# The last output part through layer 3 in whole fp32 matmuls, with a W3 padded by zeros

### What is the reference?

```python
def _L3_cond_ref(x, session_ids, channel_counts, seq_lens, W_sess, b_sess, W2, b2):
    cmask = (jnp.arange(x.shape[1])[None, :] < channel_counts[:, None]).astype(x.dtype)
    xm = x * cmask[:, :, None]
    W = W_sess[session_ids]
    b = b_sess[session_ids]
    h = jnp.einsum('bct,bch->bht', xm, W) + b[:, :, None]
    h = jax.nn.gelu(h, approximate=False)
    out = jnp.einsum('bht,hs->bst', h, W2) + b2[None, :, None]
    tmask = (jnp.arange(x.shape[2])[None, :] < seq_lens[:, None]).astype(x.dtype)
    return out * tmask[:, None, :]
...
x = x + _L3_cond_ref(x, ...)
```

### Which lines change?

For part 4 only, the sums of `x3` are copied once by ScalarE to an fp32 tile (`x3whole`) and multiplied by an fp32 W3 (`w3whole`), 128 rows for each pair of batches, zero in the rows of the other pair. GELU's result is taken by W2 as it is, in fp32. The high and low halves of part 4, on ScalarE and VectorE, go; GpSimd's wait for part 4's low halves before its residual of part 2 goes too. GpSimd clears `w3whole` at the start, and ScalarE fills it beside `w3h`.

```diff
-DVE_LOW = (2, LATE)
+DVE_LOW = (2,)
...
+        w3whole = sb("w3whole", [P, 2, P], F32)
...
+        x3whole = place("x3whole", [P, T // 2], F32)
...
             nc.gpsimd.memset(tgm[:], 0.0).then_inc(s_zero, 1)
+            nc.gpsimd.memset(w3whole[:], 0.0).then_inc(s_zero, 1)
...
             gelu_low(3)
-            pool.wait_ge(s_gl_dve, 2)
             residual(2)
...
                     last.then_inc(s_w3h, 1)
+                    act.wait_ge(s_zero, 2)
+                    for h in range(2):
+                        i = 2 * (G - 1) + h
+                        nc.scalar.activation(w3whole[side(h), h, :], w3raw[side(h), i, :], ACT.Copy,
+                                             scale=live[side(h), i:i + 1]).then_inc(s_w3whole, 1)
...
-            x3_high(4)
+            act.wait_ge(s_x3, LATE + 1)
+            copy(x3whole[:], x3_sums(LATE), s_x3whole)
             gelu(3)
             gelu_high(3)
             gelu(4)
-            gelu_high(4)
...
-            x3_low(4)
             gelu_high(3)
             gelu_low(3)
             bias_and_mask(2)
-            gelu_high(4)
-            gelu_low(4, (0, 1))
             bias_and_mask(3)
...
+            def layer3_a_late():
+                pe.wait_ge(s_w3whole, 2)
+                pe.wait_ge(s_f1, before(LATE) + 1)
+                pe.wait_ge(s_x3whole, 1)
+                for h in range(2):
+                    mm(hidden(LATE, h), w3whole[:, h, :], x3whole[:], True, True).then_inc(s_hid, 1)
+
+            def layer3_b_late():
+                pe.wait_ge(d_small, 32)
+                for h in range(2):
+                    o = HID * (1 - h)
+                    pe.wait_ge(s_gelu, 2 * LATE + h + 1)
+                    last = mm(mlp_out(LATE), w2raw[:, o:o + P], graw[:, (G - 1) % 2, h, steps_of(LATE)], h == 0, h == 1)
+                last.then_inc(s_o, 1)
...
             layer3_b(2)
-            layer3_a(LATE)
+            layer3_a_late()
             layer3_b(G - 1)
-            layer3_b(LATE)
+            layer3_b_late()
```

More of the change, by code:

```diff
@@ L279, in build_program @@
         s_x3f = sem("s_x3f")
+        s_x3whole, s_w3whole = sem("s_x3whole"), sem("s_w3whole")
         s_kept_h, s_kept = sem("s_kept_h"), sem("s_kept")
@@ L1080, in layer3_b @@
                     pe.wait_ge(s_x3f, 2)
-                if n == LATE:
-                    pe.wait_ge(s_gelu, 2 * LATE)
                 g, t = PARTS[n][0], steps_of(n)
```

### Where does the old version spend its time?

How to read it: one execution, slowest core, us unless ns; L and a number is a source line. 1 busy time by engine, 2 the same in 40 slices (tenths; PEclk the granted TensorE clock), 3 DMA queues, 4 the chain that set the end, 5 groups by cost and what they waited for, 6 DMA issues and landing times.

```text
span 160.8 us, 2621 instructions; the slowest of 8 cores (158.7 to 160.8 us)
## 1 busy us (share of the span) xinstructions
PE 150.6 (94%) x830; PEld 129.3 (80%) x830; DVE 87.3 (54%) x139; ACT 72.8 (45%) x122; POOL 69.6 (43%) x63
## 2 busy tenths in 40 slices
PE   5859899999799999999999999999999999999990
PEld 4749899888588888888888888888887888888950
DVE  1886536844375666608239732152430464959882
ACT  3034684557307446079833430443533104694660
POOL 3707148828897888230455230333323030035352
PEclk9999999999999999999999999999999999999997
DMA  4966847999999855241042041020000000000113
GB/s 125 181 165 152 220 154 214 252 287 355 312 230 297 324 95 171 58 138 62 7 130 65 0 114 49 4 49 2 0 2 0 4 0 0 0 0 4 65 65 130
DMA packets 6716, 18.02 MB, mean 112 GB/s; under 512 B 1216, under 2 KB 1616, under 8 KB 6448
## 3 DMA queue, kind: packets, MB, share of 16 engines
q1 hardware_dynamic: 4864, 11.46, 25.5%
q0 software_dynamic: 1696, 6.37, 13.3%
q10 hardware_dynamic: 144, 0.04, 0.2%
HBM read 16.81 MB, written 1.05 MB: 111 GB/s over the span
## 4 chain that ended last, share of the span: by engine, by line
PE 82%; DMA 6%; issue 3%; POOL 3%; ACT 2%; SPq 0%; DVE 0%; DVEq 0%; ACTq 0%; POOLq 0%
PE turn L904 49%; PE xp L904 23%; PE rank L904 8%; DMA xraw<-x 6%; POOL adraw L393 1%; PE xp L994 1%; POOL btl L409 1%; POOL actr L409 1%; PE turn L913 1%; ACT graw L622 1%; POOL gl L409 0%; ACT bth L481 0%; DVEq L100 0%; ACT agt L481 0%; ACT x3s L481 0%
## 5 line engine op out<-in xcount | busy, mean ns | idle before, releaser
L904 PE MATMUL turn<-xth,wgh 128*128 128x512 f32 (+1 forms) x88 | 34.6, 393 | 0.0
L904 PE MATMUL turn<-xth,wgl 128*128 128x512 f32 (+1 forms) x88 | 34.5, 392 | 0.0
L904 PE MATMUL turn<-xtl,wgh 128*128 128x512 f32 (+1 forms) x88 | 34.3, 390 | 0.0
L904 PE MATMUL xp<-wdh,actr 128*128 128x512 f32 (+3 forms) x98 | 28.2, 371 | 1.1 <-POOL actr L409 1.1
L670 DVE TENSOR_TENSOR actf<-turn,sil 128x512 f32<-128x512 f32 (+1 forms) x11 | 7.6, 692 | 39.4 <-PE turn L904 39.4
L409 POOL TENSOR_TENSOR actr<-actf,actr 128x512 fp32r<-128x512 f32 (+1 forms) x11 | 16.0, 1451 | 26.7 <-ACT actr L481 26.7
L409 POOL TENSOR_TENSOR btl<-btraw,bth 128x512 fp32r<-128x512 f32 (+1 forms) x11 | 14.4, 1312 | 23.1 <-ACT bth L481 23.0
L509 ACT ACTIVATE sil<-turn 128x512 f32<-128x512 f32 (+1 forms) x11 | 6.6, 597 | 31.5 <-PE turn L904 31.5
L904 PEld LDWEIGHTS xp<-wdh,actr 128*128 128x128 f32 (+1 forms) x98 | 17.3, 189 | 4.0 <-issue 1.2
L904 PEld LDWEIGHTS turn<-xtl,wgh 128*128 128x128 f32 (+1 forms) x88 | 16.3, 185 | 3.8
L904 PEld LDWEIGHTS turn<-xth,wgh 128*128 128x128 f32 (+1 forms) x88 | 16.4, 186 | 3.1
(11 more groups left out here) (141 smaller groups left out, 274.8 us busy)
## 6 DMA issues: line engine op xcount, KB each, us to landing
wgraw<-wgu_t SPq DMA_DIRECT2D x10, 512.0 KB
wdraw<-wd_t SPq DMA_DIRECT2D x10, 256.0 KB
xraw<-x SPq DMA_DIRECT2D x2, 512.0 KB, 7.2
out<-fo SPq DMA_DIRECT2D x3, 256.0 KB, 2.1
wgraw<-wgu_t SPq DMA_DIRECT2D x1, 384.0 KB
w0raw<-w0t SPq DMA_DIRECT2D x1, 272.0 KB, 2.9
b1raw<-b1t SPq DMA_DIRECT2D x1, 256.0 KB, 9.2
a1raw<-a1t SPq DMA_DIRECT2D x1, 256.0 KB, 9.3
```

Of the source, the lines that this page charges most:

```text
L904: return nc.tensor.matmul(dst, stat, mov, start=start, stop=stop, skip_group_check=True)
```

### How long did it take before?

| | before |
|---|---|
| median of 3 runs, us | 162.65 (161.72 to 163.37) |
| the profiled execution's own time, us | 162.36 |
| its span on the slowest core, us | 160.8 (cores: 158.7 to 160.8) |
| PE busy, us (share of the span) | 150.6 (94%) |
| DVE / ACT / POOL busy, us | 87.3 / 72.8 / 69.6 |
| granted TensorE clock, mean of the core | 0.994 |
| chain that ended last: PE / DMA / issue / POOL / ACT | 82% / 6% / 3% / 3% / 2% |

### What was predicted before the run?

A chain of waits, no full engine, bounds the last ten microseconds, with the queue behind GpSimd binding. Part 4's 0.65 us plus the queue's 0.3 us give about 1.0 us off: 161.7 us, from 160.6 to 162.7.

### Faster or slower?

The edit hardly moved the run time (-0.46%).

| | before, beside it | after |
|---|---|---|
| median of 22 runs each, us | 161.98 | 161.26 |
| ratio of the times, with its 95% interval | | 0.9954 (0.9935 to 0.9973) |
| span of the slowest core in the profiled execution, us | 160.8 | 159.2 |

The account below looks back on a forecast made before the run.

Parts of the forecast that it names:

- The queue: Last output transfers waiting behind GpSimd's residual of part 2: said to bind the end, about 0.3 us to gain.
- part 4's own way: GELU, matmuls, masking, residual and last issue of part 4: said to come 0.65 us sooner.
- the residual of part 2 was to end before 156.5: GpSimd near the end: residual needs only part 2's masked output, so ends before 156.5 instead of 157.61.
- TensorE's end: Last matmul of part 4 on TensorE: forecast to end near 156.0 instead of 156.67.
- the hidden tiles: TensorE's part 4: reached near 153.0 in both kernels; two fp32 matmuls of 256 columns take about 0.95 us, before 0.9.
- GELU of part 4: ScalarE near the end: forecast to end still near 155.0.
- GELU of part 3: ScalarE, needing one copy for two: forecast to start this GELU up to 0.4 us sooner.
- One matmul was to hide under GELU: TensorE behind part 4's GELU: only one fp32 matmul of 0.47 us left exposed, the other hidden.
- The rival, fp32 matmuls that cost twice as much: Part 4's fp32 matmuls with weight loads cost double, delaying GELU and end: about 163.6 us; slower by over 1% given 0.05.
- The sum: End of the kernel: 0.65 us of part 4's way plus 0.3 us of the queue, about 1.0 us off.

### Why was the prediction nearly right, and which term was off?

**The measured outcome and its main cause.** The change acts on part 4, the last of five output parts (parts 3 and 4 are halves of 256 steps). The kernel became 0.46% faster, 0.74 us of 162. The main cause is that the last three output transfers no longer queue behind GpSimd's residual of part 2. In the kernel before, that residual waited for VectorE's low halves of the last output part; SyncE then issued three transfers back to back, and the last one went 0.5 us after its data were ready. The change removes these halves, and with them the wait. With a similar wait, 0.23 us later than the old one, put back alone into the kernel after, the last issue went back from 6.57 to 7.32 us behind the zero (the start of the last matmul that adds to part 4's sums; 7.09 before the change), and the ratio to before was 1.002 (0.999 to 1.0051): the whole gain was gone, though TensorE ended as early as with the change. The queue alone gives about 0.36 of the 0.51 us by which the last issue came sooner; the rest is part 4's shorter way, which could count only once the queue was gone.

**The queue: forecast 0.3 us, right.** The forecast read from the rows that the queue behind GpSimd bound, with part 4's own way about 0.3 us behind it. With the residual of part 2 cut to one column in the kernel before, the last issue came 0.34 us sooner. To the end of the span that kernel won 0.51 us: the leg from the last issue to the end also fell, from 2.31 to 2.16 us (means over the cores of one execution each; single cores lie between 2.19 and 2.56, and between 2.03 and 2.31). The forecast had no term for these 0.15 us. One reading was a little off: the residual of part 2 was to end before 156.5, which is 5.0 behind the zero, and in the kernel after it ended at 5.33, since VectorE's masking of part 2 stands behind its subtraction of part 3. And the queue isn't quite gone: in the kernel after the last transfer goes 0.17 us behind its data and 0.42 behind the issue of part 3's, the least distance of two issues in any of these tails.

**Part 4's own way: forecast 0.65 us, measured 0.16.** This is the term that was mis-sized. It was taken from TensorE's end, forecast to fall from 156.67 to about 156.0 (5.18 to 4.5 behind the zero); it fell to 5.02 only. Its ingredients held: TensorE reached the hidden tiles at the same point (1.51 us behind the zero in both kernels), four records of the fp32 matmuls of 256 columns took 1.02 us including the last one's end, against the 0.95 forecast for their issue, and GELU of part 4 came 0.11 us later and ended at 3.52, where the forecast had it (155.0, 3.51 behind the zero). What the sum left out is what the faster ScalarE set off. GELU of part 3 began 0.6 us sooner (forecast: up to 0.4), and so VectorE's copy and subtraction of part 3 (the high half and a low half of GELU's result) now fell beside operations of GpSimd on SBUF tensors: the copy took 0.95 us instead of 0.38 and ended 0.15 us behind GpSimd's residual of part 1, the same 0.15 us as in the kernel before, where it began later; the subtraction took 0.92 us instead of 0.42 and ended 0.28 us behind GpSimd's own low half. TensorE, which works in program order, waited 0.55 us for that subtraction before it came to part 4. Both rose with GpSimd beside them and fell again without it: with the residual of part 1 cut to one column in the kernel after they took 0.29 and 0.42 us, TensorE ended at 4.49, and the kernel was 0.64% faster than before (0.9936, 0.9902 to 0.997).

The Trainium skill, "SBUF — State Buffer", section "Who interferes with whom", says that a VectorE instruction with two SBUF inputs contends with a GpSimd instruction that reads SBUF, that a VectorE copy or cast contends with GpSimd when it runs in a mode that uses two ports, and that the later of the two is blocked until the first is done. By that rule a copy in that mode (no run shows the mode itself) had to end after GpSimd's residual of part 1, which ended at 152.58, and the trace agrees: the copy ended at 152.73.

That 4.49 meets the 4.5 of the forecast is partly luck. Its steps, GELU ending near 155.0 and one fp32 matmul of 0.47 us behind it, add up to 155.5 (4.0), and no row gives the half microsecond more that the forecast's 156.0 has. One matmul was to hide under GELU; in the kernel with that residual cut the two W2 matmuls began only 0.13 us before GELU ended, since part 3's matmuls stand ahead of them, and took 1.10 us.

**The rival, fp32 matmuls that cost twice as much: didn't happen.** The forecast gave it 163.6 us. The two hidden tiles took 1.02 us against 0.91 before, gaps included, and the two W2 matmuls 1.03 us, the first of them still waiting behind part 3.

**The sum.** Forecast 1.0 us off; measured 0.74, of which the profiled executions show 0.69 behind the zero: 0.36 for the queue and 0.15 for part 4's way at the last issue, and 0.18 in the leg behind it (means over the cores). The direction, the binding chain and the size class were read rightly from the rows; the error was to leave out part 3, whose halves now fell beside GpSimd's operations and whose matmuls stand ahead of part 4's on TensorE. That the time itself, 161.26 us, lies so near the 161.7 forecast says little: the forecast took its 1.0 us off the 162.65 of three runs, and the kernel before, run beside the other, took 161.98.

The same hold-up shows what the wait was good for. With it taken off in the kernel before and nothing else changed, VectorE's two subtractions of part 4 took 1.72 us instead of 0.76, and the kernel was slower than before, at 1.004 (1.0008 to 1.0071). The gain thus needs both halves of the change: the low halves gone, and the wait gone.

What isn't settled: which half of the fp32 path, W3's or W2's, gives the 0.15 us of part 4's way was not tried, and why the last leg is shorter is only argued. It goes with the time between the issue of part 2's transfer and the last one: 0.9 us where the leg was 2.31 (before) and 2.30 (wait put back), 1.16 to 2.6 us where it was 2.13 to 2.16 (after, and the three other kernels). These are means of one execution each, and the cores of one kernel differ by more than that.

### What carries over to other kernels?

At the end of a kernel look at the queue of output transfers in program order: an earlier part that is late by a wait of its own delays the last part, and freeing it can be worth more than shortening the last part's arithmetic. When an engine starts sooner, lay its new interval against GpSimd's: here a VectorE copy or subtraction between SBUF tensors that began during a GpSimd operation on such tensors ended only after it. And a wait that looks needless may be keeping two engines apart; taken off alone here it made the kernel slower.

### What did the runs show of the hardware that was not expected?

What VectorE reads decides whether GpSimd holds it up. Subtractions and copies from SBUF were held up as told above, but the masking, whose first input lies in PSUM, took 0.75 us beside a GpSimd subtraction of 0.73 us that started at the same moment, and 0.75 us for part 0 in the kernel before, where GpSimd was idle (147.41 to 148.16). The low halves of `x3`, also from PSUM, took 0.88 us for two right beside GpSimd's residual of part 1.

It goes the other way too, in one pair of rows. Earlier in the kernel before, a GpSimd subtraction that began while VectorE subtracted between SBUF tensors took 1.65 us; the one of the same size ahead of it, which began with VectorE idle, took 1.29:

```profile
144.52 0.69 DVE L652 TENSOR_TENSOR gl<-graw,gh 128x512 fp32r<-128x512 f32 x1
144.72 1.65 POOL L409 TENSOR_TENSOR gl<-graw,gh 128x512 fp32r<-128x512 f32 x1 [0.59 <-ACT gh L481]
```

In the kernel before with the wait taken off, TensorE's granted clock fell on three cores before TensorE was through. This view of that kernel gives, for stretches of its slowest core, each engine's busy time (instructions), the granted clock, and the share and GB/s of DMA:

```profile
150.00:153.00 3.00, 3.00 (x19) 2.36 (x17) 2.52 (x5) 2.22 (x6) 1.29 (x1) 1.00 0.15 56
153.00:156.00 3.00, 1.88 (x9) 1.21 (x8) 2.77 (x5) 1.52 (x4) 2.00 (x2) 1.00 0.22 87
156.00:157.00 1.00, 0.86 (x4) 0.69 (x4) 0.72 (x2) 0.00 (x0) 0.00 (x0) 0.72 0.37 147
```

The granted clock was 1.00 until 156.00 and 0.72 on average in the microsecond after it, between the two levels of 1.0 (2.4 GHz) and 0.5 (1.2 GHz); before it fell TensorE had stood still for 1.01 us, waiting for VectorE. That alone doesn't explain the fall: on the other five cores TensorE stood still about as long and kept 1.00 until it was through. On the three cores TensorE ended at 6.35 to 6.38 us behind the zero, on the other five at 6.13 to 6.16. So of the loss in that kernel some 0.2 us on these three cores is the clock, and the rest the wait for VectorE.
